# Sharing the SBUF-to-SBUF moves of a frequency loop between two DMA-issuing engines

**Profiler page.** One profiled execution on the slowest core, in us unless ns is written; L12 is line 12 of the kernel. 1 busy time (PEld: TensorE's weight loads), 2 busy tenths in 40 slices (PEclk: granted clock), 3 DMA queues, 4 the chain that ended last, 5 costly groups with the idle time before them and its releaser, 6 DMA issues.

```text
span 358.2 us, 9592 instructions; the slowest of 8 cores (345.3 to 358.2 us)
## 1 busy us (share of the span) xinstructions
PE 293.8 (82%) x4083; PEld 225.5 (63%) x4083; DVE 212.3 (59%) x338; ACT 180.0 (50%) x291; POOL 75.1 (21%) x71
## 2 busy tenths in 40 slices
PE   0979859979988899986498989799498999867593
PEld 0455459736834788864477868587376878643592
DVE  1967896897690957754267656466264767331162
ACT  0899882548456877743157646465354667000000
POOL 4400630994543100111001111011011101110000
PEclk9999988989989999999599999999789999989697
DMA  7995700040003937896919896989756665633034
GB/s 186 316 316 192 190 0 2 16 90 2 0 0 73 221 92 134 148 164 101 102 40 145 166 171 101 165 109 112 93 106 137 96 83 88 110 73 40 5 153 207
DMA packets 30644, 40.69 MB, mean 114 GB/s; under 512 B 6968, under 2 KB 27674, under 8 KB 30106
## 3 DMA queue, kind: packets, MB, share of 16 engines
q1 hardware_dynamic: 25862, 35.71, 48.3%
q0 software_dynamic: 4320, 3.98, 9.5%
q10 hardware_dynamic: 420, 0.39, 0.7%
HBM read 18.06 MB, written 8.45 MB: 74 GB/s over the span
## 4 chain that ended last, share of the span: by engine, by line
PE 52%; issue 6%; DMA 6%; DVE 2%; ACT 1%; SPq 0%; ACTq 0%
PE mixed L1089 18%; PE ring L1069 18%; PE ring L1106 5%; PE x_bank L1063 5%; PE ring L1124 5%; DMA w_in<-wf 3%; DMA xn<-xn 3%; PE ring L1113 1%; DVE xn L1190 1%; SPq L989 0%; PE x_bank L1098 0%; ACT hf L1211 0%; DVE xs L1162 0%; ACT packed L1211 0%; DVE wf L1207 0%
## 5 line engine op out<-in xcount | busy, mean ns | idle before, releaser
L1211 ACT ACTIVATE hf<-ring 128x512 f32<-128x512 f32 x131 | 71.6, 595 | 79.7 <-PE ring L1069 79.4
L1198 DVE COPY hf<-ring 128x512 f32<-128x512 f32 x125 | 80.9, 685 | 51.8 <-PE ring L1069 51.8
L1069 PE MATMUL ring<-v_mov,m_sta 128*128 128x128 f16 x1024 | 71.0, 222 | 14.2 <-issue 12.9
L1069 PEld LDWEIGHTS ring<-v_mov,m_sta 128*128 128x128 f16 x1024 | 60.4, 99 | 24.8 <-issue 19.1
L1089 PE MATMUL mixed<-hf,xs 128*32 128x128 f32 x2046 | 71.7, 281 | 1.3 <-issue 1.3
L1089 PEld LDWEIGHTS mixed<-hf,xs 128*32 128x32 f32 x2046 | 53.9, 112 | 9.1 <-issue 3.1
L995 POOL DMA_DIRECT2D w_in<-wf x30 | 20.9, 700 | 181.6 <-DVE wf L1207 181.4
L1211 ACT ACTIVATE xs<-x_bank 64x256 f32<-64x256 f32 x62 | 37.7, 609 | 1.8 <-PE x_bank L1063 0.7
L1203 DVE TENSOR_TENSOR x<-ring,x 128x392 f32<-128x392 f32 x32 | 17.5, 562 | 27.8 <-PE ring L1124 19.1
L1106 PE MATMUL ring<-xn,inv 128*64 128x256 f32 x128 | 20.3, 436 | 13.2 <-issue 4.7
L426 PE MATMUL ring_b<-signs_padded,conv_w 128*128 128x448 bf16 x126 | 26.5, 370 | 3.6 <-DVE x L800 3.6
(11 more groups left out here) (117 smaller groups left out, 308.5 us busy)
## 6 DMA issues: line engine op xcount, KB each, us to landing
xn<-xn SPq DMA_DIRECT2D x62, 128.0 KB, 2.7
z_in<-signals_scratch SPq DMA_DIRECT2D x32, 128.0 KB, 8.0
w_in<-wf POOLq DMA_DIRECT2D x30, 128.0 KB, 9.2
signals_scratch<-w_in SPq DMA_DIRECT2D x7, 512.0 KB, 9.0
out_dram<-x SPq DMA_DIRECT2D x2, 1568.0 KB, 5.2
w_in<-in_c_fwd SPq DMA_DIRECT2D x4, 512.0 KB, 13.7
fwd<-in_c_both SPq DMA_DIRECT2D x16, 128.0 KB, 7.3
inv<-in_c_inv SPq DMA_DIRECT2D x16, 128.0 KB, 8.8
```

What stands on the lines that cost most here:

```text
L1069: mm = nc.tensor.matmul(bank[:, 128 * i:128 * i + 128], m_sta[:, 4 * k + i, :], v_mov[:, 2 * UF * u:2 * UF * u + 2 * UF], start=True, stop ...
L1198: copy(hf[u % 2][:, :, :, 4 * k:4 * k + 4], bank.rearrange("p (e r f) -> p f r e", r=2, f=UF)).then_inc(saved[name], 1)
L1211: saver(act, "act", lambda dst, src: nc.scalar.activation(dst, src, ACT.Copy))
```

**Timings so far.**

- time, median of 2 runs: 361.85 us (360.9 to 362.79)
- the profiled execution: time, span of its slowest core: 360.05 us, 358.2 us
- spans of the eight cores: 345.3 to 358.2 us
- mean granted TensorE clock by core: 0.932 to 0.956
- TensorE (PE) busy: 293.8 us, 82%
- VectorE (DVE) busy: 212.3 us, 59%
- ScalarE (ACT) busy: 180.0 us, 50%
- GpSimd (POOL) busy: 75.1 us, 21%
- DMA queue of SyncE (q1): 35.71 MB, 48.3% of 16 engines' span
- `xn<-xn`, the moves, issued by SyncE: 62, 128.0 KB each, median 2.7 us to landing
- `z_in<-signals_scratch`, SyncE: 32, 128.0 KB each, median 8.0 us to landing

**Reference program.**

```python
x = x + conv_ref(ln_c(x), ...)                 # binarised 3x3 convolution, batch norm
t = to_tokens(x)                               # (32, 64, 3136)
t = t + ffn_ref(ln_t(t), ...)                  # the part that the change is in

def ffn_ref(x, sigma, phi, M_u, Mpp, Mpm, ...):
    # along the tokens of each image: FFT of length 4096 with 16 spectral filters,
    # a matrix per filter, plus three delays; the branch with the largest weight counts
    U_plus = irfft(rfft(phi)[None, :, :, None] * rfft(u)[:, :, None, :])
    ...
    out = einsum('btkd,k,kde->bte', U_plus, s, Mpp) + einsum('btkd,k,kde->bte', U_minus, s, Mpm)
```

**Modification.** ScalarE issues the moves of images 2 and 3 of every unit; SyncE those of images 0 and 1. For units 0 to 13 ScalarE does so between its first copy (chunk 0) and its second (chunk 2) of the matrices two iterations on, which is the first iteration after the unit's products are done. For units 14 and 15 it does so when its copies are all done.

```diff
@@ sync
                 if u >= 1:
-                    move_y(sp, u - 1, range(NIMG))
+                    move_y(sp, u - 1, (0, 1))
@@
-        def saver(eng, name, copy):
+        def saver(eng, name, copy, also):
             for chunk in order[name]:
                 stage, u, k = chunk
+                also(stage, u, k)
@@ scalar
-            saver(act, "act", lambda dst, src: nc.scalar.activation(dst, src, ACT.Copy))
-            move_y(act, NUNIT - 1, (2, 3))
+            def move_half(stage, u, k):
+
+                if stage == "h" and u >= 2 and k == 2:
+                    move_y(act, u - 2, (2, 3))
+
+            saver(act, "act", lambda dst, src: nc.scalar.activation(dst, src, ACT.Copy), move_half)
+            for u in range(NUNIT - 2, NUNIT):
+                move_y(act, u, (2, 3))
@@ vector
-            saver(dve, "dve", nc.vector.tensor_copy)
+            saver(dve, "dve", nc.vector.tensor_copy, lambda stage, u, k: None)
```

**Outcome.** The edit cost 9.9% of the run time.

The changed kernel takes 395.89 us (median of 12 runs, 391.94 to 401.47); the kernel before took 360.99 us beside it (10 runs). The ratio is 1.0986, 95% interval 1.0919 to 1.1053: about 35 us slower. The ratio counts only the runs outside the chip's slower state, so it is not quite that of the two medians. The profiled execution took 396.26 us, its slowest core (core 4) 394.5 us; all eight cores lie between 381.2 and 394.5 us.

A forecast was written before the change was run, and what follows sets the result against it. The prediction took TensorE, busy 82% of the span, to set the pace in the loop. From 361.9 us it took 4.4 for shorter waits and added 2.8 for ScalarE's issues: 360.3 us, range 355.5 to 366.

The forecast's parts named there:

- Issued about 1.5 us later, but on a queue that is nearly empty: Moves of images 2 and 3, now from ScalarE: issued about 1.5 us later than before, with little ahead in the queue.
- the 2.7 us median of the kernel before: Moves feeding the inverse step: each lands 2.7 us after its issue in the median, 12.6 us at worst.
- The delay itself: Images 2 and 3 in the unit loop: ScalarE issues their moves about 1.5 us later than SyncE did.
- The wait that was to be shortened: TensorE ahead of the inverse step: the wait shown was read as one for moves issued about 9 us earlier.
- The gain of 4.4 us: TensorE's waits ahead of the inverse step: half of the 8.9 us in seven waits counted as gained, 4.4 us.
- ScalarE's hold: Two issues delay ScalarE's matrices copies by 1.4 us; 0.2 us of TensorE stall in each of fourteen iterations, 2.8 us.
- The 1.97 us that the prediction took as SyncE's slowest issue: Slowest issue on SyncE, 1.97 us, taken as the length of a ScalarE issue in the strongest case for a slower kernel.
- The way to the other side that the prediction named: Long ScalarE issues make copies about 1 us too late in fourteen iterations: about 375 us; slower by over 2% had 0.10.

**Why the prediction was wrong.**

**The main cause.** The change moves the issue of images 2 and 3 from ahead of GpSimd's `w_in` transfers (two moves of 128 KB a unit, with the inverse step's results) to behind them. In the median a move issued ahead of `w_in`, by SyncE, lands in 2.5 us, one issued behind it, by ScalarE, in 9.2 us, and the inverse step, due about 8 us after the late issue, waits: 31.7 us of idle TensorE ahead of it on the median core, against 12.8 before. With the issue put ahead of ScalarE's first copy, and so ahead of `w_in`, the kernel took 365.9 us beside 365.7 us of the kernel before; with the late place kept and `w_in` cut from 128 KB to 1 KB a move, which leaves out most of the inverse step's results, the moves landed in 3.4 us and it took 337.8 us beside 365.2.

**"Issued about 1.5 us later, but on a queue that is nearly empty": this step failed.** The prediction took the 2.7 us median of the kernel before as a property of the move, and the long landings as a matter of its queue. With SyncE issuing images 2 and 3 at the late moment, in place of ScalarE, the kernel still took 390.0 us, and with ScalarE issuing early the moves landed in 2.9 us; the queue decides neither. The Trainium skill, "DMA: Bandwidth & Descriptors", section "Issuing engines are not separate DMA queues", says that transfers started by ScalarE, SyncE or GpSimd run on the same sixteen DMA engines and interleave. These runs agree: 9.2 us on the emptier queue behind `w_in`, 2.9 us ahead of it.

**The delay itself** was put at 1.5 us. In the iteration from 205.44 us the moves start 3.4 us after SyncE's, while the third of four issues by SyncE started about 1.4 us after the first (half of the 2.77 us for four): 2.0 us later than before. Where the inverse step had to wait, ScalarE's first copy and so the issue came later still (8.2 us after SyncE's in the next iteration). The delay alone cost little: with `w_in` cut to 1 KB the late place stayed, and 3.0 us of idle time ahead of the inverse step were left on the median core.

**The wait that was to be shortened.** The prediction read a 1.42 us wait of the kernel before as one for the moves. That was right, and its cause was in the trace already. The issues of that kernel between 198.9 and 199.7 us (KB each, median us to landing):

```profile
w_in<-wf POOLq DMA_DIRECT2D x2, 128.0 KB, 8.4
xn<-xn SPq DMA_DIRECT2D x1, 128.0 KB, 9.4
```

The fourth move of that set went out beside `w_in`, whose issue started at 198.86, and took 9.4 us, while the four of the set have a median of 3.3. One of four moves was caught in that iteration; the change put two of four behind `w_in`, on the slowest core in each of the thirteen iterations that have both. The gain of 4.4 us was therefore no gain. With the issue on ScalarE's queue at the early moment the waits did fall, to 7.9 us, but no gain in time showed (365.9 and 365.7 us): idle time ahead of the products rose in their place, from 3.9 to 10.2 us on the median core, and no run shows its cause.

**ScalarE's hold** was put at 0.2 us of TensorE in each of fourteen iterations, 2.8 us. It came as 9.5 to 12.2 us a core, in four or five waits of up to 4.2 us: not every issue is a little long, but a few are very long (maximum 5.06 us against a median of 0.62). On each of the eight cores these are the pairs of issues behind the last four 512 KB stores of signals: they follow the store by 0.8 to 2.1 us and take 3.7 to 5.8 us, every other pair in the loop at most 2.6 us. No run took the stores away. The kernel before showed such a hold on SyncE, 6.67 us for two issues 1.0 us behind a store:

```profile
210.73 0.44 SPq L1015 DMA_DIRECT2D signals_scratch<-w_in  x1
...
211.69 6.67 SPq L1010 DMA_DIRECT2D z_in<-signals_scratch  x2
```

The 1.97 us that the prediction took as SyncE's slowest issue was the slowest among the moves only. The way to the other side that the prediction named, long issues on ScalarE, was thus there, but it was the smaller part: without any issue by ScalarE in the loop the late place still took 390.0 us beside 365.7. What the hold adds to that is not settled, since the kernel before took 365.7 us beside the one run and 361.0 beside the other. With `w_in` held back until the next unit's moves had landed, ScalarE's issuing (367.1 us) and SyncE's (367.7 us) cost the same, beside 361.6 us of the kernel before.

**The sum, by rows of the two slowest cores.** Idle ahead of the inverse step 35.6 - 13.2 = 22.4 us; idle ahead of the matrices 13.7 - 14.2 = -0.5 us (the new wait for ScalarE stands where 12.9 us of "issue" stood before); idle ahead of the products 3.1 - 1.3 = 1.8 us; busy time 305.9 - 293.8 = 12.1 us. That is 35.8 us, and the spans differ by 394.5 - 358.2 = 36.3 us. The busy time, a third of it, is longer for the same matmuls at a lower clock, which the prediction had no term for: after a gap of 4.48 us the granted clock stood at 0.50 (1.2 GHz), and eight matmuls took 1.98 us instead of 1.08. Of the 12.1 us, 10.8 lie in the inverse step and in the signals and matrices that follow it. By medians of the eight cores the spans differ by 35.3 us, the idle time ahead of the inverse step by 18.9 and that ahead of the matrices by 4.5: the slowest core of the kernel before had more idle time ahead of its matrices than most (14.2 us, median 7.4).

**Open.** Why `w_in` slows what comes behind it is not shown. Each of its moves gathers 128 partitions of `wf` into four partitions of `w_in`. By the Trainium skill, "SBUF — State Buffer", section "Door 1: The DMA port swizzle", the DMA bandwidth depends on how many of SBUF's ports the partitions reach, and four neighbours that begin at a multiple of four share one; no run here spread the four rows over more partitions.

**What to carry to other kernels.**

A transfer's time to landing belonged here to its place in the stream of all queues, not to the transfer: before an issue is moved by 2 us, look at what other engines issue in those 2 us, and ask how far ahead of its consumer the landing would then be if it took as long as its slowest neighbour. A spread such as 2.0 to 12.6 us under a median of 2.7 is the sign; split it by moment of issue, and the neighbour shows. When a wait has appeared, cut the suspected neighbour to almost nothing and leave everything else: that showed here in one run what holding transfers back had left open. Look for long issues on every transfer of an engine, not only on the one to be moved.

**What was not expected of the hardware.**

- An issue can hold its engine for microseconds, whichever engine it is: 5.06 us for one on ScalarE with the change, 7.47 us for two on SyncE with the late place there, and both at once (6.16 and 5.42 us) beside a 512 KB store. On ScalarE the long ones in the loop were all behind such a store.
- Cutting 30 transfers of 128 KB, a tenth of the bytes (3.98 of 40.69 MB), to 1 KB, which leaves out most of the inverse step's results, left the time 7.4% below that of the kernel before, even with the moves in the late place; `fwd` and `inv` then land in 2.8 and 2.6 us, where they took 7.3 and 8.8 us in the kernel before.
- In this trace a late transfer feeds on itself: the gap lowers TensorE's clock, the next first copy comes later (4.45 us after the inverse step's start at 220.91, against 2.44 us after that at 206.32), and with it the next moves are issued later still.
